# GpSimd's order in the first layer, and local attention's first units moved into the projections

### What is the reference?

```python
# layer 0: causal ALiBi attention, 16 heads of 16, then a SwiGLU FFN (256 -> 1024 -> 256)
x = x + ga * (softmax((q @ k.T + causal + alibi) / 4) @ v @ Wo + bo)
h = layernorm(x) * (1 + cb) + sb
x = x + gb * ffn(h)
# layer 1: local attention, 8 heads of 128, windows of 64, then a top-1 mixture of 8 experts
q = l2norm(q) * q_scale; k = l2norm(k) * k_scale
attn = softmax(8 * q @ k_window.T + mask)
x = x + ga * ((attn @ v_window) * sigmoid(h @ Wg.T + bg)) @ Wo.T
logits = h2 @ router_w.T        # h2: the layer's second normalisation
```

### Which lines change?

In layer 0, GpSimd's `residual_bias` of the next batch moves ahead of `third_parts`; the last two of the four third parts wait until the FFN's normalised rows are written; in the prologue `third_max_part(0, 0)` stands ahead of the low pieces of the FFN weights. In layer 1, the four v projections follow units 1, 3, 4 and 5 in place of 1, 3, 5 and 7; scores and maxima of units 0 and 1 and the exponentials of unit 0 move from `c_core` into `c_in`; unit 6 is scaled before unit 7 is summed; the router rows stand ahead of the last transposes, and the logits are turned in bank 3 in place of bank 4.

```diff
@@ -43,6 +43,9 @@
 KM_W = [S - P * kt for kt in range(NT)]
 KM_OFF = [0, 512, 1024, 896]
 KM = sum(KM_W)
+
+
+V_AFTER = (1, 3, 4, 5)
 
 
 GATHERS = (0, 5, 10, 14, TILES)
@@ -389,7 +392,7 @@
                 sp.dma_start(h_kept_d[bass.ds(b * P, P), :], hs.rearrange("p t e -> p (t e)"))\
                     .then_inc(s["d_kept"], 16)
 
-            sp.wait_ge(s["c_v"], TILES)
+            sp.wait_ge(s["c_p"], 2 * TILES)
             sp.dma_start(shg, chunks(sg_d)).then_inc(s["in_sh"], 16)
             sp.dma_start(shu, chunks(su_d)).then_inc(s["in_sh"], 16)
             sp.dma_start(shd, chunks(sd_d)).then_inc(s["in_sh"], 16)
@@ -448,6 +451,7 @@
                 for i in range(4):
                     if i == 2 and ln is not None:
                         ln_pool(ln)
+                        pool.wait_ge(s["xhat_ready"], NT * (ln + 1))
                     pool.wait_ge(s["a_p2"], 4 * b + i + 1)
                     gp.tensor_tensor(parts[:, i, 2, :], resid[:, i, :], parts[:, i, 1, :], ALU.subtract)\
                         .then_inc(s["a_p3"], 1)
@@ -465,17 +469,17 @@
                     .then_inc(s["a_m4"], 1)
 
             third_parts(0)
+            third_max_part(0, 0)
             for i, (raw, high, low) in enumerate(w0_pieces):
                 pool.wait_ge(s["w_high"], i + 1)
                 gp.tensor_tensor(low, raw, high, ALU.subtract).then_inc(s["w_low"], 1)
-            third_max_part(0, 0)
             pool.wait_ge(s["gates_in"], 32)
             residual_bias(0, NT)
             with pool.Fori(0, B - 1) as b:
                 third_max_part(b, 1)
                 ln_pool(2 * b + 1)
+                residual_bias(b + 1, NT * (2 * b + 2))
                 third_parts(b + 1, 2 * b + 2)
-                residual_bias(b + 1, NT * (2 * b + 2))
                 third_max_part(b + 1, 0)
             third_max_part(B - 1, 1)
             ln_pool(2 * B - 1)
@@ -682,32 +686,36 @@
                     ac.activation(sq[:, u % 2, :], banks(2 + 2 * (u % 2)), ACT.Square).then_inc(s["c_sq"], 1)
                     if u >= 2:
                         qk_out(u - 2)
-                    if u % 2 == 1:
-                        t = u // 2
+                    if u in V_AFTER:
+                        t = V_AFTER.index(u)
                         act.wait_ge(s["c_v"], NT * b + t + 1)
                         ac.copy(v_tile(t), banks(0)).then_inc(s["c_ve"], 1)
                 qk_out(2 * NT - 2)
                 if d is not None:
                     d_turned(d)
-                qk_out(2 * NT - 1)
+                exponentials(b, 0)
                 if d is not None:
                     d_rows(d)
+                qk_out(2 * NT - 1)
+
+            def exponentials(b, i):
+                act.wait_ge(s["c_mx"], 2 * NT * b + i + 1)
+                for hh in range(4):
+                    last = ac.activation(pr1[:, i % 2, hh, :], pr1[:, i % 2, hh, :], ACT.Exp,
+                                         bias=nmax1[:, i % 2, hh:hh + 1], scale=-1.0,
+                                         accum_out=rsum1[:, i % 2, hh:hh + 1])
+                last.then_inc(s["c_e"], 1)
 
             def c_core(b, more):
                 u0 = 2 * NT * b
-                for i in range(2 * NT + 4):
+                for i in range(1, 2 * NT + 4):
                     if 3 <= i < 2 * NT + 3:
                         w = i - 3
                         act.wait_ge(s["c_oT"], u0 + w + 1)
                         ac.copy(oT1[:, (w // 2) % 2, 4 * (w % 2):4 * (w % 2) + 4, :].rearrange("p h n -> p (h n)"),
                                 ps[:, 6, :]).then_inc(s["c_oe"], 1)
                     if i < 2 * NT:
-                        act.wait_ge(s["c_mx"], u0 + i + 1)
-                        for hh in range(4):
-                            last = ac.activation(pr1[:, i % 2, hh, :], pr1[:, i % 2, hh, :], ACT.Exp,
-                                                 bias=nmax1[:, i % 2, hh:hh + 1], scale=-1.0,
-                                                 accum_out=rsum1[:, i % 2, hh:hh + 1])
-                        last.then_inc(s["c_e"], 1)
+                        exponentials(b, i)
                     if i == 2 * NT and more:
                         h_out(b + 1, s["c_xT"], s["c_h"], 1, 0, 2, hT_hi, s["h_high"])
 
@@ -1001,24 +1009,36 @@
                 v.tensor_scalar(small[:, 0:32], ps[:, 1, 0:32], 1.0, None, ALU.add).then_inc(s["c_g1"], 1)
                 dve.wait_ge(s["c_g1"], b + 1)
                 v.reciprocal(g1[:, :], small[:, 0:32]).then_inc(s["c_gate"], 1)
-                for t in range(NT):
-                    for u in (2 * t, 2 * t + 1):
-                        dve.wait_ge(s["c_sq"], 2 * NT * b + u + 1)
-                        v.reduce_sum(ssq[:, u % 2, :], sq[:, u % 2, :].rearrange("p (h d) -> p h d", h=H1), AX_X)\
-                            .then_inc(s["c_ss"], 1)
-                        dve.wait_ge(s["c_ss"], 2 * NT * b + u + 1)
-                        v.tensor_scalar(ssq[:, u % 2, :], ssq[:, u % 2, :], 1e-24, None, ALU.max)\
-                            .then_inc(s["c_rk0"], 1)
-                    for u in (2 * t, 2 * t + 1):
-                        dve.wait_ge(s["c_rk"], 2 * NT * b + u + 1)
-                        if u >= 2:
-                            dve.wait_ge(s["c_qT"], 2 * NT * b + u - 1)
-                        v.tensor_tensor(qn[:, u % 2, :].rearrange("p (h d) -> p h d", h=H1),
-                                        banks(2 + 2 * (u % 2)).rearrange("p (h d) -> p h d", h=H1),
-                                        rnorm[:, u % 2, :].unsqueeze(2).to_broadcast([P, H1, D1]), ALU.mult)\
-                            .then_inc(s["c_qn"], 1)
-                        if between is not None:
-                            between(u)
+                def squares(u):
+                    dve.wait_ge(s["c_sq"], 2 * NT * b + u + 1)
+                    v.reduce_sum(ssq[:, u % 2, :], sq[:, u % 2, :].rearrange("p (h d) -> p h d", h=H1), AX_X)\
+                        .then_inc(s["c_ss"], 1)
+                    dve.wait_ge(s["c_ss"], 2 * NT * b + u + 1)
+                    v.tensor_scalar(ssq[:, u % 2, :], ssq[:, u % 2, :], 1e-24, None, ALU.max)\
+                        .then_inc(s["c_rk0"], 1)
+
+                def normed(u):
+                    dve.wait_ge(s["c_rk"], 2 * NT * b + u + 1)
+                    if u >= 2:
+                        dve.wait_ge(s["c_qT"], 2 * NT * b + u - 1)
+                    v.tensor_tensor(qn[:, u % 2, :].rearrange("p (h d) -> p h d", h=H1),
+                                    banks(2 + 2 * (u % 2)).rearrange("p (h d) -> p h d", h=H1),
+                                    rnorm[:, u % 2, :].unsqueeze(2).to_broadcast([P, H1, D1]), ALU.mult)\
+                        .then_inc(s["c_qn"], 1)
+                    if between is not None:
+                        between(u)
+
+                for t in range(NT - 1):
+                    squares(2 * t)
+                    squares(2 * t + 1)
+                    normed(2 * t)
+                    normed(2 * t + 1)
+                squares(2 * NT - 2)
+                normed(2 * NT - 2)
+                squares(2 * NT - 1)
+                masked_max(b, 0)
+                normed(2 * NT - 1)
+                masked_max(b, 1)
 
             def c_core(b, more):
                 u0 = 2 * NT * b
@@ -1033,7 +1053,7 @@
                         dve.wait_ge(s["c_ri"], 2 * u0 + 2 * w + 1)
                         v.tensor_tensor(rinv1[:, w % 2, :], rinv1[:, w % 2, :],
                                         g1[:, t * H1 + 4 * hg:t * H1 + 4 * hg + 4], ALU.mult).then_inc(s["c_ri"], 1)
-                    if i < 2 * NT:
+                    if 2 <= i < 2 * NT:
                         masked_max(b, i)
                     if 0 <= w < 2 * NT:
                         dve.wait_ge(s["c_ri"], 2 * u0 + 2 * w + 2)
@@ -1076,7 +1096,7 @@
                 else:
                     v.tensor_tensor(h[:, tiles, :], xhat[:, tiles, :], rows, ALU.mult).then_inc(s["d_h0"], 1)
 
-            def d_logits(b, bank=4):
+            def d_logits(b, bank=3):
                 dve.wait_ge(s["d_l"], b + 1)
                 v.tensor_copy(logits[:, bass.ds(b * (NT * NEXP), NT * NEXP)], ps[:, bank, 0:NT * NEXP])\
                     .then_inc(s["d_lc"], 1)
@@ -1564,30 +1584,31 @@
                     last.then_inc(s["c_qT"], 1)
 
                 pe.wait_ge(s["h_low"], KE * (B + b) + KE)
-                for t in range(NT):
-                    for u, col in ((2 * t, 0), (2 * t + 1, INNER)):
-                        if u >= 2:
-                            pe.wait_ge(s["c_qn"], 2 * NT * b + u - 1)
-                        project(2 + 2 * (u % 2), col, t).then_inc(s["c_p"], 1)
-                        if u == 0:
-                            turn_rows(1, qn[0:H1, 1, 0:S], "c_gx", "c_gp", b)
-                        if u >= 2:
-                            qk_T(u - 2)
-                    if t == 0:
-                        pe.wait_ge(s["c_g1"], b + 1)
-                    else:
```

(38 more changed lines are left out.)

### What did one profiled run look like?

The page is one execution under the profiler, slowest core; times in us unless marked ns, Lnnn a source line. Parts: engine busy times, 40 slices in busy tenths (PEclk is TensorE's granted clock), DMA queues, the critical chain, the costliest instruction groups (busy, mean ns, idle before and its releaser), DMA issues.

```text
span 1137.6 us, 16527 instructions
## 1 busy us (share of the span) xinstructions
PE 998.3 (88%) x5743; PEld 685.6 (60%) x5744; DVE 560.3 (49%) x1423; ACT 374.8 (33%) x673; POOL 186.4 (16%) x169
## 2 busy tenths in 40 slices
PE   6679898989898986989899899989989999999990
PEld 4245564557455743767777677867777556566650
DVE  2563656365636463345645564663654462333324
ACT  2234213521352133334533543543453221111110
POOL 3310200020002000004203301500420014000015
PEclk9779899989998999889999999999989999999995
DMA  8961800180027001220000000000030931111105
GB/s 213 193 220 24 89 2 1 26 85 1 1 30 80 1 2 43 106 84 1 2 1 1 19 0 0 18 0 0 0 130 1 336 121 61 47 41 43 44 35 150
DMA packets 45122, 64.03 MB, mean 56 GB/s; under 512 B 7206, under 2 KB 37802, under 8 KB 44566
## 3 DMA queue, kind: packets, MB, share of 16 engines
q1 hardware_dynamic: 42444, 56.31, 21.0%
q0 software_dynamic: 2640, 7.21, 2.0%
HBM read 38.90 MB, written 11.83 MB: 45 GB/s over the span
## 4 chain that ended last, share of the span: by engine, by line
PE 72%; DVE 13%; ACT 5%; issue 4%; DMA 3%; POOL 2%; SPq 1%; DVEq 0%; POOLq 0%; ACTq 0%
PE ps L1264 14%; PE ps L1549 8%; PE ps L1277 7%; PE ps L1723 7%; PE ps L1637 5%; PE ps L1740 4%; PE ps L1338 3%; PE ps L1357 3%; PE ps L1537 3%; DVE arena L891 2%; PE ps L1603 2%; PE ps L1381 2%; PE ps L1237 2%; DVE ssq L1007 2%; DVE arena L1016 2%
## 5 line engine op out<-in xcount | busy, mean ns | idle before, releaser
L891 DVE TENSOR_REDUCE arena<-ps 128x1 f32<-128x512 f32 (+3 forms) x256 | 119.7, 488 | 61.9 <-PE ps L1340 55.9
L1549 PE MATMUL ps<-arena_parts,gates_bc_parts 128*128 128x512 f32 x384 | 109.9, 408 | 4.2 <-DVE arena L1016 3.7
L598 ACT ACTIVATE arena<-ps 128x1280 f32<-128x1280 f32 x64 | 77.5, 1236 | 100.9 <-PE ps L1383 100.4
L1338 PE MATMUL ps<-arena 99*128 99x512 bf16 (+3 forms) x256 | 82.4, 331 | 14.1 <-DVE arena L891 9.9
L1264 PE MATMUL ps<-arena_parts,gates_bc_parts 128*128 128x512 f32 x256 | 90.1, 442 | 0.8 <-ACT arena_parts L555 0.7
L505 POOL TENSOR_TENSOR rnorm<-ssq,minus_half 128x8 f32<-128x8 f32 x32 | 52.7, 1646 | 229.6 <-DVE ssq L1010 229.6
L800 DVE SCALAR_TENSOR_TENSOR utmp<-ps,gates_bc 128x256 f32<-128x256 f32 x64 | 26.9, 421 | 118.5 <-PE ps L1637 57.2
L1549 PEld LDWEIGHTS ps<-arena_parts,gates_bc_parts 128*128 128x128 f32 x384 | 69.5, 189 | 24.5 <-DVE arena L1016 9.3
L1723 PE MATMUL ps<-arena,gates_bc 128*128 x184 | 82.9, 593 | 0.5 <-ACT gates_bc L749 0.5
L1381 PE MATMUL ps<-arena 102*128 102x512 bf16 (+3 forms) x256 | 66.6, 306 | 11.2 <-DMA arena<-arena 8.3
L1338 PEld LDWEIGHTS ps<-arena 99*128 99x128 bf16 x256 | 26.0, 102 | 66.8 <-DVE arena L891 37.0
(11 more groups left out here) (200 smaller groups left out, 1919.9 us busy)
## 6 DMA issues: line engine op xcount, KB each, us to landing
arena<-arena SPq DMA_DIRECT2D x96, 128.0 KB, 6.9
arena<-in_gu SPq DMA_DIRECT2D x8, 1024.0 KB, 13.9
WA<-in_dn SPq DMA_DIRECT2D x8, 512.0 KB, 12.2
routed_rows<-arena SPq DMA_DIRECT2D x23, 128.0 KB, 2.5
gates_bc<-routed_rows SPq DMA_DIRECT2D x23, 128.0 KB, 2.0
routed_out<-gates_bc POOLq DMA_DIRECT2D x23, 128.0 KB, 2.0
x_all<-in_x SPq DMA_DIRECT2D x4, 512.0 KB, 8.3
arena<-in_wkv SPq DMA_DIRECT2D x1, 2048.0 KB
```

The costliest lines, as they stand in the source:

```text
L598: ac.activation(probs[:, h % 8, :], banks(3 * (h % 2), 3)[:, 0:KM], ACT.Exp, scale=float(D0) ** -0.5).then_inc(s["a_exp"], 1)
L891: v.reduce_max(rowmax[:, h:h + 1, qt], ps[:, banks_of[u % len(banks_of)], 0:(qt + 1) * P], AX_X)\
L1338: mm(ps[:, bank, 0:(qt + 1) * P], qst[0:MAX_ROW, h, qt * P:(qt + 1) * P], kst[0:MAX_ROW, h, 0:(qt + 1) * P], start=True, stop=False)
L1549: last = mm(ps[:, bank + half, :], h[:, c, t * P:(t + 1) * P], w[:, c, col + half * 512:col + half * 512 + 512], start=(i == 0), stop=(i = ...
```

### How fast was the old version?

| | before |
|---|---|
| median time, us | 1136.27 |
| profiled execution: own time / span, us | 1139.61 / 1137.6 |
| TensorE busy | 998.3 us, 88% |
| VectorE busy | 560.3 us, 49% |
| ScalarE busy | 374.8 us, 33% |
| GpSimd busy | 186.4 us, 16% |
| mean granted TensorE clock, share of full | 0.947 |
| chain that ended last: TensorE / VectorE / ScalarE / DMA / GpSimd | 72% / 13% / 5% / 3% / 2% |

### What happened to the run time?

The edit saved 2.7% of the run time.

The changed kernel takes 1107.47 us (median of 4 runs, 1106.08 to 1108.83) against 1137.3 us of the kernel before on the same chip, a ratio of 0.9728 (95% interval 0.9709 to 0.9748): 29.8 us less.

A forecast was written before the change was run, and what follows sets the result against it. TensorE, busy 88% of the span, was taken as the bound, with gains where it stands still: 11 + 3.8 + 14.5 = 29 us, less 2 us for waits behind ScalarE's copies, giving 1109 us, range 1099 to 1122.

The forecast's parts named there:

- The normalisation: First layer, batches 0 to 2: without GpSimd work beside VectorE's four tiles, TensorE starts transposes 3.7 us sooner, 11 us in all.
- The second layer: Second layer's batch boundaries: 4.5 us at each of three with router work, 13.5 us, plus 1 us for batch 0's; 14.5 us.
- the serial stretch: Second layer, first transpose after the projections to unit 1's weighted sum: 17.6 us falls to an estimated 13 us.
- the strongest danger that was named: Projections' end stalls on unit 7's late normalisation and the moved bias stretches VectorE in attention's tail: 1140 us; slower 0.03.
- The prologue: Row maximum's third part on GpSimd goes ahead of the low weight pieces, releasing the first scores sooner: 3.8 us.
- The 2 us taken off: Deducted from the summed gain for waits behind ScalarE's copies in its new order: 2 us.

### Why was the prediction right, and where its terms were not?

The main cause of the 29.8 us is that in the first layer GpSimd no longer works while VectorE writes the FFN's normalised rows, so that TensorE hardly waits for them. With the edits of GpSimd's order alone the kernel fell by 20.7 us, of which the traces give the prologue 3.4; with the second layer's edits alone it fell by 7.8. The forecast was 1109 us, from 1099 to 1122; the kernel takes 1107.47. That the total came so close is partly luck: a term that was left out added 6.6 us, and the second layer gave 4.7 us less than its term.

- **The normalisation, forecast 11 us: right.** Four tiles of 5.08 us were set against the 1.40 us of a batch without GpSimd work. They came down to 1.38, and TensorE started 3.70 us sooner in each of three batches, 11.1 us. With GpSimd's residual bias (adding the output bias to the next batch's rows) alone out of the way, and its third parts left beside them, the tiles took 3.05 us and the kernel fell by 9.3 us, so both GpSimd operations held them, each for most of its own length. The Trainium skill, "SBUF — State Buffer", section "Who interferes with whom", has VectorE and GpSimd share one pair of SBUF ports that is locked for a whole instruction, not split. The trace agrees as far as it goes: a tile took 2.42 us beside one GpSimd operation of 2.38, and about 0.35 beside none, and VectorE copies out of PSUM take 1.28 us with GpSimd at work and 1.27 without. The ports themselves are seen in no trace. The earlier place of the bias cost nothing: in batch 0 of the changed kernel it runs for 2.35 us from 89.82 us, and VectorE's next operation starts at 94.03.

- **The clock, forecast nothing: the missed term.** The sum counted only the wait. Before, TensorE stood still for 4.1 to 4.35 us, and the FFN behind ran at a granted clock of 0.65 for its first 13.5 us in batch 1; a matmul of 512 columns took 0.80 us there, at the lower level of 1.2 GHz, against 0.50 at the full one. After, the clock is 1.00 in batches 1 and 2: the stretch from the FFN's transposes to its first down product takes 34.4 us in place of 37.5, and over three batches 6.6 us more are saved. With 36 transposes of no use put into the unchanged wait, the kernel fell by 8.7 us and that stretch took the same 34.4 us, which ties the term to the standing still. The Trainium skill, "TensorE: Matmul & The Clock Gate", section "What's actually happening", has the half clock as the default that activity lifts; the rows agree. Batch 0 gained only 0.5 us: there the clock was 0.91, although the waits were about as short as in batch 1 (0.66 and 0.42 us ahead of the transposes). With the first layer's edits alone it was 0.95 in batch 0, and with the 36 transposes 1.00. Why is open.

- **The second layer, forecast 14.5 us: the step that failed.** It gave 9.8 us in the traces and 7.8 timed. The price of the serial stretch, from the transposes of unit 6 (the q of the last tile) to the weighted sum of unit 1, was right: in batch 1 it fell from 17.6 to 13.1 us where 13 was estimated, and over the three boundaries with router work by 4.5, 3.2 and 6.0, 13.7 us where 13.5 was forecast. But these transposes themselves moved back by 1.3 us in every batch: the scores of unit 0 now stand ahead of them (0.9 us), and they wait 0.44 us for ScalarE's copy. That leaves 3.2, 2.0 and 4.7 us. In batch 0 the same delay left 0.1 us, not 1. There half of the strongest danger that was named, unit 7's late normalisation, came true: with no router rows to fill in, TensorE waits for it, as this line of the changed kernel's timeline shows:

```profile
533.25 1.09 PE L1582 MATMUL ps<-ident,arena 128*128 128x128 f32 x8 [2.04 <-DVE arena L1024]
```

- **The clock in the second layer, not named either.** The steps from unit 0's transposed exponentials to unit 1's weighted sum took 5.4 us in batch 0 before, at the full clock, and 7.2, 5.9 and 6.9 us in the other batches, where it fell (to 0.51 over 5.8 us in batch 1); after, it is 1.00 there. By that comparison some 3.9 us of the 13.7 are the clock's; this is an estimate from one trace, and no run separates it.

- **The prologue, forecast 3.8 us: right in kind.** GpSimd's third part of the row maximum no longer stands behind its pieces of the FFN weights, which gives back the 3.8 us between ScalarE's hand-over and GpSimd's start. ScalarE's hand-over itself came 0.9 us later in the second execution, so the first score product starts 2.9 us sooner. At the first weighted sum it is 3.4: between the two, TensorE's same 162 instructions took 20.0 us at a granted clock of 0.86, against 20.5 us at 0.84. This edit was not run alone.

- **The 2 us taken off** for waits behind ScalarE: part of the second layer's loss, 0.44 us a boundary, is of that kind.

### What carries over to other kernels?

Before you price a VectorE operation on SBUF, look whether GpSimd works on SBUF at that moment, and compare with a copy of the same operation that runs alone; here, moving GpSimd's work out of that moment cost nothing, as its results were wanted later. A wait of TensorE can have a second price in the stretch behind it, here 3 us behind a wait of 4.1 us: read the granted clock there and put it into the sum. When work is moved ahead of a stretch, measure the stretch from a point that the move does not shift.

### What did the runs show of the hardware that was not expected?

Work added to TensorE made the kernel faster: 36 transposes of no use in each of three waits took 4.09 us each time and shortened the kernel by 8.7 us. And GpSimd hardly pays for the overlap: its two third parts take 2.37 us against the normalisation and 2.27 us beside the copies out of PSUM, while VectorE's four tiles take 3.7 times as long. The tiles do not slow evenly: each one that meets a GpSimd operation ends just behind it, so that a tile of about 0.35 us took 2.42 us beside a single operation of 2.38.
